# GpSimd multiplies one row's units of the last batches from ScalarE's copies

**Profile.** One profiled execution on the slowest core, in us unless ns is written; L12 is line 12 of the kernel. 1 busy time (PEld: TensorE's weight loads), 2 busy tenths in 40 slices (PEclk: granted clock), 3 DMA queues, 4 the chain that ended last, 5 costly groups with the idle time before them and its releaser, 6 DMA issues.

```text
span 109.9 us, 3319 instructions; the slowest of 8 cores (106.5 to 109.9 us)
## 1 busy us (share of the span) xinstructions
PE 100.5 (91%) x1283; PEld 59.3 (54%) x1283; DVE 85.3 (78%) x106; ACT 42.9 (39%) x48; POOL 40.4 (37%) x44
## 2 busy tenths in 40 slices
PE   4949795999999699999999999999999999997693
PEld 4935352665555355565555555456655556556591
DVE  2299969649995699988689998989998999915311
ACT  4394197999999999970000000000000000011322
POOL 0075664746455464645646456463000000000000
DMA  1989992059940498115999401000000000000000
GB/s 17 238 204 303 292 343 95 8 104 233 278 169 12 105 210 296 25 18 130 350 234 194 104 6 18 11 10 12 6 0 0 6 0 6 0 0 0 0 6 0
DMA packets 5537, 11.11 MB, mean 101 GB/s; under 512 B 1905, under 2 KB 2962, under 8 KB 5394
## 3 DMA queue, kind: packets, MB, share of 16 engines
q1 hardware_dynamic: 4098, 10.21, 32.7%
q0 software_dynamic: 1280, 0.66, 4.8%
q10 hardware_dynamic: 144, 0.03, 0.2%
HBM read 10.89 MB, written 0.00 MB: 99 GB/s over the span
## 4 chain that ended last, share of the span: by engine, by line
PE 86%; DMA 6%; issue 3%; DVE 1%; ACT 1%; SPq 0%; DVEq 0%; ACTq 0%
PE t_ps L481 34%; PE h_ps L495 25%; PE plain_ps L450 19%; DMA hot_tbl<-hot_tables_dram 6%; PE t_ps L565 2%; PE plain_ps L462 2%; PE t_ps L533 1%; PE t_ps L526 1%; PE plain_ps L565 1%; PE h_ps L565 1%; PE t_ps L551 1%; PE plain_ps L543 1%; DVE hot_ones L415 0%; ACT hot_ones L349 0%; DVE hot_ones L422 0%
## 5 line engine op out<-in xcount | busy, mean ns | idle before, releaser
L395 DVE TENSOR_TENSOR prod<-t_ps,x_cols 128x1024 f32<-128x1024 f32 (+3 forms) x52 | 58.3, 1169 | 7.0 <-PE t_ps L481 3.2
L301 POOL DMA_INDIRECT x_rows<-tbl_dram,idx x40 | 40.2, 1005 | 34.8 <-DMA x_rows<-tbl_dram,idx 16.2
L481 PE MATMUL t_ps<-x_cols,w 32*128 32x256 f32 x420 | 39.1, 403 | 2.7 <-issue 1.5
L481 PEld LDWEIGHTS t_ps<-x_cols,w 32*128 32x128 f32 x420 | 24.8, 183 | 16.4 <-issue 16.0
L495 PE MATMUL h_ps<-prod,dw 128*16 128x256 f32 x420 | 28.9, 382 | 0.0
L450 PE MATMUL plain_ps<-hot_ones,hot_tbl 128*32 128x256 f32 x336 | 21.4, 399 | 1.6 <-DMA hot_tbl<-hot_tables_dram 1.5
L333 ACT ACTIVATE hot_ones<-hot_ones,one 128x1024 f32<-128x1024 f32 x17 | 19.5, 1150 | 1.6
L330 ACT ACTIVATE hot_ones<-hot_ids,idx 128x1024 f32<-128x1024 uint16 x17 | 19.3, 1136 | 1.7 <-DMA idx<-ids_in_dram 1.7
L372 DVE TENSOR_SCALAR hot_ones<-hot_ids,idx 128x1024 f32<-128x1024 uint16 x25 | 17.4, 751 | 2.9 <-DMA idx<-ids_in_dram 2.9
L495 PEld LDWEIGHTS h_ps<-prod,dw 128*16 128x16 f32 x420 | 9.9, 95 | 14.3 <-issue 8.6
L450 PEld LDWEIGHTS plain_ps<-hot_ones,hot_tbl 128*32 128x32 f32 x336 | 11.5, 115 | 10.1 <-issue 4.2
(11 more groups left out here) (44 smaller groups left out, 24.9 us busy)
## 6 DMA issues: line engine op xcount, KB each, us to landing
hot_tbl<-hot_tables_dram SPq DMA_DIRECT2D x4, 512.0 KB, 6.4
hot_ids<-hot_ids_dram SPq DMA_DIRECT2D x5, 256.0 KB, 6.2
w<-w_dram SPq DMA_DIRECT2D x1, 1216.0 KB
w<-w_dram SPq DMA_DIRECT2D x1, 832.0 KB
x_rows<-tbl_dram,idx POOLq DMA_INDIRECT x40
hot_tbl<-hot_tables_dram SPq DMA_DIRECT2D x1, 640.0 KB
dw<-dw_dram SPq DMA_DIRECT2D x1, 616.0 KB
w<-w_dram SPq DMA_DIRECT2D x1, 576.0 KB
```

The lines of the kernel that those rows point to most:

```text
L301: pool.indirect_dma_start(x_rows[:, n, t, E * c:E * c + E], None, dram[f"tbl_{ORDER[CF * J + c]}"], bass.IndirectOffsetOnAxis(ap=idx[:, at ...
L395: nc.vector.tensor_tensor(prod[:, o % PROD_RING, 0:n, :], slots_of(o), xj, ALU.mult).then_inc(s_prod, 1)
L481: last = nc.tensor.matmul(t_ps[:, o % T_RING, r % 2, slot, :], w[rows, W_BLOCK0[of[1]] + of[0], :], x_cols[rows, of[0], :], start=True, st ...
```

**Starting point.**

- median of 3 runs: 112.39 us (111.84 to 112.73)
- profiled execution: its own time: 111.55 us
- profiled execution: span of the slowest core (of 8): 109.9 us (106.5 to 109.9)
- TensorE matmuls busy, instructions: 100.5 us (91%), 1283
- VectorE busy: 85.3 us (78%), 106
- ScalarE busy: 42.9 us (39%), 48
- GpSimd busy: 40.4 us (37%), 44
- granted TensorE clock by core: 0.984 on two cores, 1.0 on six

**Task.**

```python
e = stack([tbl_f[ids[:, f]] for f in range(40)], axis=1)      # 2048 x 40 x 32
xi, xj = e[:, idx_i, :], e[:, idx_j, :]                       # the 780 pairs i < j
t = einsum('bpe,pef->bpf', xi, W)                             # a 32x32 matrix for each pair
p = einsum('bpf,bpf->bp', t, xj)
h = p @ dense_w + dense_b                                     # 780 -> 16
z = (h - mean(h)) * rsqrt(var(h) + 0.001) * gamma + beta
h = concatenate([z, dense_ctx], axis=1)                       # 32
h = maximum(h @ W_top1 + b_top1, 0)                           # 512
h = maximum(h @ W_top2 + b_top2, 0)                           # 256
y = h @ W_top3
```

**Modification.** The two ops of a batch hold rows 0, 3 and 1, 2 instead of 0, 1 and 2, 3. In batches 19 to 27, where an op ends with units of row 3 (all but batch 22), ScalarE copies those units (two, in batch 27 one) from PSUM to `t_copy`, a ring of three, and GpSimd multiplies them from there into `prod`, once it has issued all gathers. VectorE multiplies the rest of the op. TensorE waits for ScalarE's copy too before it reuses the slot, and for GpSimd's product before it reduces it. ScalarE instead of VectorE copies the columns of chunks 7, 8 and 9 from PSUM. ScalarE's early `Sqrt` on a spare tile now comes behind batch 22's place.

```diff
-OPS = [... for slots in BATCHES for rs in ((0, 1), (2, 3))]
+ROWS = ((0, 3), (1, 2))
+BANK = {r: n for rs in ROWS for n, r in enumerate(rs)}
+OPS = [... for slots in BATCHES for rs in ROWS]
...
 ACT_COPIES = {2: 0, 4: 1}
+ACT_LAST_COPIES = tuple(range(7, CHUNKS))
+ACT_COLS = tuple(ACT_COPIES.values()) + ACT_LAST_COPIES
+DVE_COLS = tuple(J for J in range(CHUNKS) if J not in ACT_COLS)
+FIRST_SHARED = 19
+SHARED = [2 * b for b in range(FIRST_SHARED, N_BATCH) if OPS[2 * b][-1][0] == CF - 1]
+COPY_RING = 3
...
+        def shared_units(o):
+            return sum(r == CF - 1 for r, _, _ in OPS[o]) if o in SHARED else 0
...
 GpSimd:
+            for at in range(n_idx):
+                gather(at)
+            for made, o in enumerate(SHARED):
+                n, own, J = shared_units(o), len(OPS[o]) - shared_units(o), OPS[o][-1][2]
+                if made == 0 or OPS[SHARED[made - 1]][-1][2] != J:
+                    wait_cols(pool, J + 1)
+                pool.wait_ge(s_t_copy, made + 1)
+                pool.wait_ge(s_red, o + 1 - PROD_RING)
+                xj = x_cols[:, J, :].rearrange("p (u b) -> p u b", u=1).to_broadcast([P, n, NB])
+                nc.gpsimd.tensor_tensor(prod[:, o % PROD_RING, own:own + n, :], t_copy[:, made % COPY_RING, 0:n, :], xj,
+                                        ALU.mult).then_inc(s_prod_pool, 1)
...
 ScalarE:
+            for J in range(ACT_LAST_COPIES[0], CHUNKS):
+                for b in range(FIRST_BATCH[J], FIRST_BATCH[J + 1] if J + 1 < CHUNKS else N_BATCH):
+                    if b == FIRST_BATCH[J] and J in ACT_LAST_COPIES:
+                        act.wait_ge(s_plain, GATHER_CHUNKS.index(J) + 1)
+                        nc.scalar.activation(x_cols[:, J, :], plain_ps[:, 0, :], ACT.Copy).then_inc(s_cols_act, 1)
+                    o = 2 * b
+                    if o in SHARED:
+                        n, copied = shared_units(o), SHARED.index(o)
+                        act.wait_ge(s_t, o + 1)
+                        if copied >= COPY_RING:
+                            act.wait_ge(s_prod_pool, copied + 1 - COPY_RING)
+                        nc.scalar.activation(t_copy[:, copied % COPY_RING, 0:n, :], t_ps[:, o % T_RING, 1, 0:n, :],
+                                             ACT.Copy).then_inc(s_t_copy, 1)
+                    if b == FIRST_BATCH[CHUNKS - 1] - 1:
+                        act.wait_ge(s_eps, 1)
+                        nc.scalar.activation(no_use2[:, :], eps[:, :], ACT.Sqrt)
             act.wait_ge(s_const, 16 * N_CONST)
-            act.wait_ge(s_eps, 1)
-            nc.scalar.activation(no_use2[:, :], eps[:, :], ACT.Sqrt)
...
 VectorE:
-                n, J = len(units), units[-1][2]
+                n, J = len(units) - shared_units(o), units[-1][2]
...
-                    if J >= len(ACT_COPIES):
+                    if J in DVE_COLS:
...
-                    nc.vector.tensor_tensor(prod[:, o % PROD_RING, 0:n, :], slots_of(o), xj, ALU.mult).then_inc(s_prod, 1)
+                    nc.vector.tensor_tensor(prod[:, o % PROD_RING, 0:n, :], slots_of(o)[:, 0:n, :], xj, ALU.mult).then_inc(s_prod, 1)
...
 TensorE:
                             pe.wait_ge(s_prod, o + 1 - T_RING)
+                            if o - T_RING in SHARED:
+                                pe.wait_ge(s_t_copy, SHARED.index(o - T_RING) + 1)
...
-                            last = nc.tensor.matmul(t_ps[:, o % T_RING, r % 2, slot, :], ...
+                            last = nc.tensor.matmul(t_ps[:, o % T_RING, BANK[r], slot, :], ...
...
                 for n in range(len(OPS[o])):
+                    if o in SHARED and n == len(OPS[o]) - shared_units(o):
+                        pe.wait_ge(s_prod_pool, SHARED.index(o) + 1)
```

More of the change, by code:

```diff
@@ L42 @@
     BATCHES += [tuple(_slots[n:n + 2]) for n in range(0, len(_slots), 2)]
-OPS = [[(r, I, J) for r in rs for I, J in slots if CF * I + r < CF * J + CF - 1] for slots in BATCHES for rs in ((0, 1), (2, 3))]
+ROWS = ((0, 3), (1, 2))
+BANK = {r: n for rs in ROWS for n, r in enumerate(rs)}
+OPS = [[(r, I, J) for r in rs for I, J in slots if CF * I + r < CF * J + CF - 1] for slots in BATCHES for rs in ROWS]
 NO, N_BATCH = len(OPS), len(BATCHES)
@@ L147, in dlrm_tower @@
         hot_ones = sb("hot_ones", [P, ONES_RING, CF, NB])
+        t_copy = sb("t_copy", [P, COPY_RING, 2, NB])
         one = sb("one", [P, 1])
@@ L200, in dlrm_tower @@
         s_prod = sem("s_prod")
+        s_t_copy = sem("s_t_copy")
+        s_prod_pool = sem("s_prod_pool")
         s_red = sem("s_red")
@@ L249, in wait_cols @@
         def wait_cols(engine, n):
-            if n <= len(ACT_COPIES):
-                engine.wait_ge(s_cols_act, n)
+            if n - 1 in ACT_COLS:
+                engine.wait_ge(s_cols_act, ACT_COLS.index(n - 1) + 1)
             else:
-                engine.wait_ge(s_cols_dve, n - len(ACT_COPIES))
+                engine.wait_ge(s_cols_dve, DVE_COLS.index(n - 1) + 1)
         block = stack.enter_context(nc.Block())
@@ L292, in _, with gather @@
         def _(pool):
-            pool.wait_ge(s_ids, 16)
[L294 to L304, removed]
+            def gather(at):
+                n, t, c = at // (BT * CF), at // CF % BT, at % CF
+                J = GATHER_CHUNKS[n]
+                if at:
+                    pool.wait_ge(s_sent, at)
+                pool.indirect_dma_start(
+                    x_rows[:, n, t, E * c:E * c + E], None, dram[f"tbl_{ORDER[CF * J + c]}"],
+                    bass.IndirectOffsetOnAxis(ap=idx[:, at:at + 1], axis=0), engine_sem=s_sent,
+                ).then_inc(s_x[J], 16)
+            pool.wait_ge(s_ids, 16)
+            for at in range(n_idx):
[9 more added lines that the diff above has]
+                                        ALU.mult).then_inc(s_prod_pool, 1)
         @block.scalar
@@ L478, in interact @@
                             pe.wait_ge(s_prod, o + 1 - T_RING)
+                            if o - T_RING in SHARED:
+                                pe.wait_ge(s_t_copy, SHARED.index(o - T_RING) + 1)
                         for r in [r for r, I, J_of in OPS[o] if (I, J_of) == of]:
                             rows = slice(E * r, E * r + E)
-                            last = nc.tensor.matmul(t_ps[:, o % T_RING, r % 2, slot, :], w[rows, W_BLOCK0[of[1]] + of[0], :],
+                            last = nc.tensor.matmul(t_ps[:, o % T_RING, BANK[r], slot, :], w[rows, W_BLOCK0[of[1]] + of[0], :],
                                                     x_cols[rows, of[0], :], start=True, stop=True, tile_position=(E * r, 0))
```

**Estimate beforehand.** VectorE was taken to bound the late batches, and TensorE's 2.06 us a batch after the change. Saving 1.6 us over eight batches and 0.8 us from column copies, together 2.4 us, gave 110.0 us, range 108.5 to 112.2 us.

**After the run.** Change in run time: -3.5%.

| | before | the change |
|---|---|---|
| median, 4 executions each | 112.34 us (111.84 to 112.73) | 108.92 us (107.86 to 109.71) |
| ratio, 95% interval | | 0.9653 [0.9543, 0.9763] |
| profiled execution: its own time, span of the slowest core (of 8) | 111.55 us, 109.9 us | 109.71 us, 108.2 us (104.8 to 108.2) |
| median of the eight spans of that execution | 108.35 us | 105.90 us |
| VectorE busy | 85.3 us | 80.7 us |

The kernel is faster: by 3.4 us (3.0%) in the medians, by 3.5% in the ratio. Medians here are over all executions, while ratios leave out slow ones, in which one die lagged at a lower granted clock or the time was over 1.5% above the fastest. A later comparison on one chip, 14 executions of the change against 29 of the kernel before, gave less: 111.05 against 112.89 us (1.6%), ratio 0.9861 [0.9752, 0.9969].

A forecast was written before the change was run, and what follows sets the result against it.

The forecast's parts named there:

- VectorE set the pace: Batches 19 to 27: VectorE's two 1,220 ns multiplications make 2.44 us a batch; the change leaves it 1.90 us.
- GpSimd's multiplication would keep up: Shared units: GpSimd could take three times VectorE's 684 ns and keep 2.06 us a batch, with two batches of lag.
- The eight batches, forecast at 18.0 us: Batch 19 to 27: 2.2 us a batch, 18.0 us where it was 19.56 us, 1.6 us saved.
- a floor of 16.9 us: Eight intervals at TensorE's 2.06 us a batch with 0.4 us of transposes, which would save 2.7 us.
- the new waits: Batch 19 to 27: expected to keep part of the 2.7 us saving, leaving 2.2 us a batch and 1.6 us saved.
- the late end of the gathers "costs little": GpSimd's gathers end at about 76 us, soon after batch 19's blocks, which was said to cost little.
- The 0.8 us for the copies of columns 7 and 8: Ahead of the batch 19 to 27 stretch: VectorE's copies for columns 7 and 8, moved to ScalarE, give 0.8 us.
- The 0.2 us behind batch 27: The sum held no term here; the tail behind the last reduction was called untouched.
- The total: forecast 2.4 us: Whole kernel: 1.6 us from the eight batches and 0.8 us from the column copies, together 2.4 us, to 110.0 us.

**Why the prediction was right in its main mechanism and wrong in its size.**

**What caused the gain.** VectorE set the pace of the late batches, and handing away row 3's units shortened them: from batch 19's blocks to batch 27's the kernel before took 19.5 us, and the change 18.02 us on every core that GpSimd doesn't hold. That is 1.5 us. ScalarE's copies of columns give 0.25 us between batch 14 and 19 (12.15 to 11.91 us on most cores), and the stretch behind batch 27 gives 0.2 us (4.59 to 4.40; with the sharing alone it took 4.39). Together 1.9 us on a core that isn't held, and about 1.7 us on a middle one, as the median core took 18.2 us for the eight batches. With the sharing alone the median span of a core was 107.10 us, with the whole change 106.65 us, before 108.40 us (1.75 us more); with the rows regrouped and nothing else 108.50 us, and with the column copies added to that 108.40 us.

**That VectorE set the pace, and that GpSimd's multiplication would keep up: right.** The prediction gave that multiplication up to 2.06 us before it mattered; it took 1.27 us. With GpSimd's product left out, late cores took the same 18.02 us.

**The eight batches, forecast at 18.0 us: the number is right for an unheld core (18.02), and partly by luck.** The forecast put a floor of 16.9 us (2.06 us a batch and 0.4 us of transposes) and 1.1 us for the new waits. The 1.1 us are there, but over half of them is no new wait: batch 19 takes 2.67 us, 0.61 us over the floor, and took that before as well. Three batches take 2.24 us, as their blocks run 1.26 us instead of 1.08, which is 0.54 us together; the one with the transposes takes 2.43 us and the other three 2.07. In those three batches VectorE's half multiplication of the batch before ended only 0.05 to 0.07 us before the blocks began, on all cores of the change's trace that weren't held there, and 0.22 us or more before the blocks of 1.08 us. ScalarE's copy of the same slot had ended 0.17 us or more before in either case. That points to the slot's wait for VectorE, which is an old wait too; it wasn't tried apart.

**That the late end of the gathers "costs little": wrong on early cores.** With the change GpSimd issued its last gather at 73.9 to 75.1 us, hardly sooner on early cores than on late ones, and its first product began at 74.9 to 76.1 us. A core that is at batch 19 by 70 us then takes up to 19.47 us for the eight batches; with the product left out such a core took 18.03. In three traces, two of the change and one of the sharing alone, the slowest core wasn't held (18.02 or 18.03 us), so the kernel's time loses less than the spans do.

**The 0.8 us for the copies of columns 7 and 8: mis-sized, 0.25 us measured.** A copy of 415 ns off VectorE isn't 415 ns off the path: only chunk 7's copy was in it, and batch 18's blocks, behind the copy of chunk 8, already ran at 1.07 us. The 0.2 us behind batch 27 was put at nothing in the sum.

**The total: forecast 2.4 us (2.1%); measured 3.4 us in the medians and 3.5% in the ratio (interval 2.4% to 4.6%), and 1.8 us and 1.4% (0.3% to 2.5%) when measured again.** The step that failed is the one from a sum over the batches of one core to the time of the slowest of eight. The prediction added 1.6 us for the eight batches and 0.8 us for the copies, and let the result stand for the kernel's time. The traces show 1.9 us where it had 2.4, and yet the first comparison gave more than 2.4: the forecast gain was too small although its sum was too large. The two profiled executions differ by 1.84 us, and the repeat gave 1.84 us, both near 1.9. The other 1.5 us of the first comparison is in none of the parts that were run apart, and its cause stays open. The two intervals just meet, and most of the difference lies in the executions of the change: its median went from 108.92 to 111.05 us, that of the kernel before only from 112.34 to 112.89.

Three things spread the cores by more than that, whatever the kernel. One is the start: the first blocks of batch 8 began at 39.2 to 45.5 us over the cores of all traces, at 45.5 us on a core on which TensorE had waited 2.9 us for a table's load. One is the stretch from batch 8 to 14, which took 17.9 to 21.5 us. The third is the clock. On the slowest core with the change, the second layer's matmuls took 3.65 us where the slowest core before took 2.02. Before:

```profile
103.24 2.02 PE t_ps L565 x16
```

After:

```profile
99.24 0.48 ACT hot_ones L393
99.85 3.65 PE t_ps L613 x16
103.51 0.22 PE h_ps L613 x2
```

and its granted clock in that stretch was 0.61 (window, busy us of TensorE, its weight loads, VectorE, ScalarE and GpSimd, the clock):

```profile
96.00:99.00 3.00, 2.15 (x20) 1.59 (x18) 1.27 (x5) 0.29 (x1) 0.00 (x0) 1.00 0.00 0
99.00:103.00 4.00, 3.33 (x19) 3.18 (x16) 0.88 (x2) 0.84 (x2) 0.00 (x0) 0.61 0.01 4
```

A mean granted clock under 0.99 was shown by 7 of 32 cores in the first four executions of the change, by 43 of 112 in the repeat, and by 95 of 232 in the 29 of the kernel before. In the repeat, cores at full clock had a mean span of 106.2 us with the change and 107.7 us before, and those with one such drop 108.1 and 109.6 us: the change is worth 1.5 us at either, a drop 1.9 to 2.0 us. That the first executions met fewer drops fits the larger gain. It isn't all of it, as their cores at full clock had a mean span of 105.8 us, 0.4 us less than in the repeat. Whether the start and the stretch from batch 8 to 14 made the rest isn't shown.

**What to carry to other kernels.**

When work is handed from the engine that sets the pace to an idle one, add up the gain batch by batch down to the next engine's own pace, not by the durations removed: three copies of 415 ns gave 0.25 us, and half a multiplication, 0.53 us in each of seven of the eight batches, gave 1.5 us. Ask when the helping engine is first free, as a queue of its own can hold the cores that run ahead. And where the time is that of the slowest of eight cores with a spread of several us, compare a stretch of the trace on all cores before believing a difference of one or two us between medians of four.

**What the runs showed of the hardware.**

GpSimd multiplies 128x512 float32 from SBUF in 1,273 ns and 128x256 in 727 ns, so 2.13 ns for an element of a row ((1,273 - 727) / 256) and about 180 ns besides; VectorE needs 692 ns for the same 512, out of PSUM. The Trainium skill, GPSIMD Engine Reference, section "Elementwise — side-by-side cycle accounting", puts GpSimd at about 2.6 cycles of 1.2 GHz for an element, an estimate of 2.17 ns; the trace agrees.

VectorE wasn't slowed by GpSimd beside it: 1,217 ns for the whole multiplication with GpSimd at work and 1,216 ns with its products left out, 692 ns for the half one in both. The Trainium skill, SBUF — State Buffer, section "Who interferes with whom", says that a VectorE instruction with at most one input in SBUF, outside the two-port modes, doesn't contend with GpSimd. By that rule these multiplications, which read one input from PSUM, are safe, and the trace agrees; no run here had both inputs in SBUF.

The granted clock fell from full to half speed, from 2.4 to 1.2 GHz, for 3.41 us at a time. Where it fell differed from core to core: at 8 to 10 us, at about 30 or 47 us, or at 100 to 106 us. On the slowest core with the change it fell at 99.9 us, after TensorE had been busy for 2.15 of the 3 us from 96 to 99. Where it fell into the layers behind the last reduction, these took 13.8 us instead of 12.1 to 12.2.
